# Two heads' wide score blocks issued as a pair of 64-row products

### Which function is being tuned?

```python
q = q * cos + _rotate_half(q) * sin
k = k * cos + _rotate_half(k) * sin
k = jnp.repeat(k, N_REP, axis=1)
...
scores = jnp.einsum('bhqd,bhkd->bhqk', q, k) / jnp.sqrt(jnp.float32(HEAD_DIM))
causal = jnp.tril(jnp.ones((S, S), dtype=bool))
scores = jnp.where(causal, scores, -jnp.inf)
attn = jax.nn.softmax(scores, axis=-1)
out = jnp.einsum('bhqk,bhkd->bhqd', attn, v)
```

### Which lines change?

The list of steps gives the maxima's units two at a time, ahead of the work that used to stand between them. Ahead of the first of the two, TensorE waits until both banks are free; the second waits for nothing. The products of units with one head (512 and 384 columns) read only that head's 64 rows of queries and keys, at row position 0 or 64 of the array. Units with two heads keep their 128 rows. What `max_evac` and `max_psum` count stays as it was.

```diff
--- before.py
+++ after.py
@@ -219,8 +219,8 @@
             for i in range(NM_):
                 if f is not None and i in STATS_AT:
                     out.append(("stats", 0, STATS_AT.index(i)))
-                if m is not None:
-                    out.append(("max", i // 6, i % 6))
+                if m is not None and i % 2 == 0:
+                    out += [("max", i // 6, i % 6), ("max", i // 6, i % 6 + 1)]
 
                 if t is not None and e is not None and i in LAST_QUAD_AT:
                     out.append(quad(NQ - 1, "_last")[LAST_QUAD_AT.index(i)])
@@ -353,15 +353,19 @@
                         pe.wait_ge(ones_loaded[par], 32)
                     if i % (6 * NU // 2) == 0:
                         pe.wait_ge(stacked[i // (6 * NU // 2)], 16 * STACKS * (m + 1))
-                    if not (first(m) and i < 3):
-                        pe.wait_ge(max_evac, NM_ * m + i - 2)
+                    if i % 2 == 0:
+                        if not (first(m) and i < 2):
+                            pe.wait_ge(max_evac, NM_ * m + max(i - 1, 0))
                     w, nh = (j + 1) * P, len(heads)
                     for x, a in enumerate(heads):
-                        last = nc.tensor.matmul(ps[:, MAXB + i % 3, x * w:(x + 1) * w], qs[par][:, n, j * P:(j + 1) * P],
-                                                kp[par][:, a, n // 2, 0:w], start=(x == 0), stop=(nh == 1))
+
+                        r = slice(64 * a, 64 * a + 64) if nh == 1 else slice(0, P)
+                        last = nc.tensor.matmul(ps[:, MAXB + i % 3, x * w:(x + 1) * w], qs[par][r, n, j * P:(j + 1) * P],
+                                                kp[par][r, a, n // 2, 0:w], start=(x == 0), stop=(nh == 1),
+                                                tile_position=(64 * a if nh == 1 else 0, 0))
                     if nh == 2:
                         diag = ps[:, MAXB + i % 3, 0:nh * w].rearrange("p (a k) -> p a k", k=w)[:, :, w - P:w]
-                        last = nc.tensor.matmul(diag, identb[:, 0, :], maskb[:], start=False, stop=True)
+                        last = nc.tensor.matmul(diag, identb[:, 0, :], maskb[:, :, :], start=False, stop=True)
                     last.then_inc(max_psum, 1)
                 elif what == "shift":
 
```

### What did one profiled run look like?

One profiled execution on the slowest core, in us unless ns is written; L12 is line 12 of the kernel. 1 busy time (PEld: TensorE's weight loads), 2 busy tenths in 40 slices (PEclk: granted clock), 3 DMA queues, 4 the chain that ended last, 5 costly groups with the idle time before them and its releaser, 6 DMA issues. The chain is left out here.

```text
span 1698.9 us, 26970 instructions
## 1 busy us (share of the span) xinstructions
PE 1535.0 (90%) x9768; PEld 1238.9 (73%) x9768; DVE 891.7 (52%) x2146; ACT 591.3 (35%) x1220; POOL 499.4 (29%) x375
## 2 busy tenths in 40 slices
PE   1589999999999689999999999966599999999997
PEld 1466666766765568878878888955488888888886
DVE  6586776677672356545465465565233333333332
ACT  0014444544456224232342242211233333333333
POOL 4332213212200034342353341201233333333332
PEclk9679999999999789999999999988799999999999
DMA  2553355236320324344343342010862222222221
GB/s 69 107 107 83 57 89 113 56 73 120 78 43 14 128 87 134 115 132 127 90 146 106 99 121 56 1 25 13 302 210 37 37 38 38 38 39 39 38 38 26
DMA packets 96239, 138.78 MB, mean 82 GB/s; under 512 B 10880, under 2 KB 61824, under 8 KB 96112
## 3 DMA queue, kind: packets, MB, share of 16 engines
q1 hardware_dynamic: 76720, 106.89, 23.7%
q0 software_dynamic: 19392, 30.16, 9.5%
HBM read 79.18 MB, written 57.28 MB: 80 GB/s over the span
## 5 line engine op out<-in xcount | busy, mean ns | idle before, releaser
L1890 PE MATMUL ps<-W,xT 128*128 x1206 | 318.0, 399 | 8.4 <-DMA W<-w_scratch 8.4
L459 ACT ACTIVATE prob<-ps 128x512 f32<-128x512 f32 x320 | 188.2, 601 | 211.5 <-PE ps L392 207.2
L1890 PEld LDWEIGHTS ps<-W,xT 128*128 128x128 f32 x1206 | 213.9, 190 | 43.6 <-issue 8.8
L1986 DVE TENSOR_TENSOR h<-sl,ps 128x256 f32<-128x256 f32 x201 | 84.7, 421 | 283.7 <-ACT sl L1956 283.7
L1865 POOL DMA_INDIRECT out<-yo,qs x67 | 106.4, 1588 | 307.4 <-ACT yo L1968 291.2
L360 PE MATMUL ps<-kp,qs 128*128 128x512 f32 (+3 forms) x512 | 172.0, 388 | 23.6 <-DMA kp<-qk_scratch 15.3
L540 DVE CUSTOM_DVE_ANT_0 ps<-ps,causal 128x512 f32<-128x512 f32 (+1 forms) x256 | 157.4, 637 | 53.1 <-PE ps L360 51.8
L1956 ACT ACTIVATE sl<-ps 128x256 f32<-128x256 f32 x201 | 77.5, 386 | 249.2 <-PE ps L1890 249.2
L360 PEld LDWEIGHTS ps<-kp,qs 128*128 128x128 f32 x512 | 95.8, 204 | 81.2 <-issue 43.8
L386 PE MATMUL ps<-qs,kp 128*128 128x512 f32 (+3 forms) x512 | 139.2, 337 | 1.8 <-DMA qs<-negT 1.8
L78 PE MATMUL ps<-W,hT 128*128 x402 | 129.6, 322 | 0.1
(11 more groups left out here) (262 smaller groups left out, 3537.0 us busy)
## 6 DMA issues: line engine op xcount, KB each, us to landing
W<-w_scratch SPq DMA_DIRECT2D x72, 256.0 KB, 5.8
qk_scratch<-qk SPq DMA_DIRECT2D x24, 512.0 KB, 2.8
qs<-qk_scratch SPq DMA_DIRECT2D x96, 128.0 KB
rt<-in_L_ffn_w SPq DMA_DIRECT2D x24, 384.0 KB, 3.8
w_scratch<-whi SPq DMA_DIRECT2D x24, 384.0 KB, 2.6
w_scratch<-wlo SPq DMA_DIRECT2D x24, 384.0 KB, 2.8
kp<-qk_scratch SPq DMA_DIRECT2D x96, 64.0 KB
x_sb<-in_L_attn_x POOLq DMA_DIRECT2D x8, 512.0 KB, 6.4
```

Of the source, the lines that this page charges most:

```text
L459: nc.scalar.activation(o, w, ACT.Exp, scale=HD ** -0.5).then_inc(exp_done, 1)
L1890: last = nc.tensor.matmul(ps[:, HB + s % 3, :], l, r, start=(n == 0), stop=(n == 5))
L1986: nc.vector.tensor_tensor(h32[s % 2], sl[s % 2], ps[:, HB + s % 3, 256:512], ALU.mult).then_inc(h_ready, 1)
```

### How long did it take before?

| | before |
|---|---|
| median time of 3 executions | 1699.92 us (1697.59 to 1702.62) |
| profiled execution, its time | 1700.72 us |
| its span in the trace | 1698.9 us |
| PE busy | 1535.0 us, 90% |
| DVE busy | 891.7 us, 52% |
| ACT busy | 591.3 us, 35% |
| products of the maxima, L360 | 512, 172.0 us busy |
| evacuations of the maxima, L540 | 256 instructions of two kinds, 157.4 us busy |

### What was expected?

The prediction took TensorE to bound the softmax attention: 26 us removed by overlap, 23 us added by shape changes, waits cancelling against saved entries, so about 3 us net gain. It forecast 1697 us, range 1678 to 1717.

### What happened to the run time?

Change in run time: +1.5%.

The changed kernel is slower: 1725.09 us (median of 4, 1722.65 to 1728.31) against 1701.27 us (median of 4, 1697.59 to 1703.2) for the kernel before. The ratio is 1.0152, with a 95% interval from 1.0121 to 1.0182, which is about 26 us; the two medians lie 24 us apart.

What follows compares the result with a forecast made beforehand.

Steps and rivals of the forecast that it cites:

- The bound: Softmax attention, first third of the kernel: TensorE limits, busy 97.16 of 100 us, so columns taken from it shorten the kernel.
- The overlap: Maxima's wide products: 128 pairs stream at once in the array's two halves; with perfect overlap 26 us would go.
- The price of a change of shape: Around each pair of maxima's products: entering and leaving cost 0.09 us each, 256 changes, 23 us added.
- The waits: Maxima's pairs need two of three banks free; the few more waits that show cancel against entries saved after short masking products.
- The way to the other side: Tighter banks stop TensorE 0.15 us at each of 192 pairs, 29 us, ending at 1726; slower by over 0.3%: 0.35.

### Why was the prediction wrong?

The forecast was 1697 us, a small gain; measured were 1725.09 us, which is outside its range. The loss of some 26 us has three causes. Giving the units in pairs behind a wait for two free banks costs 0.76% (13 us), shown by the kernel with the new order and 128-row products throughout (ratio 1.0076). TensorE's granted clock fell to half for some 6.8 us in each of five rounds, which costs 1.5 us a round, 7 to 8 us in all. It is read from the same 71 products at either clock: from the first evacuation of a round to the thirteenth it is 13.26 us with the clock at 0.74 and 11.78 us with it at 1.00. The borders of the 64-row form cost the rest, 6 to 10 us; that is a difference (the other half of the 1.52%, or 17 us in the trace, less the clock's 7 to 8), and no kernel measured it by itself over all rounds. In a full round at full clock it is 1.0 us.

- **The bound: this step failed for a part of the stage.** The forecast took TensorE as the limit of the whole softmax attention, from its busy share of 97.16 us in 100. For most of a round that holds: TensorE is busy for the whole of the 46.82 us from the thirteenth evacuation to the last one's. In the first twelve units, a quarter of the pairs, VectorE sets the pace, busy for 11.47 of 11.73 us:

```profile
228.15:239.88 11.73, 9.45 (x73) 6.26 (x73) 11.47 (x43) 3.87 (x7) 1.66 (x1) 1.00 0.77 105
239.88:286.70 46.82, 46.82 (x349) 33.46 (x347) 30.11 (x77) 23.20 (x40) 12.28 (x10) 1.00 0.36 83
```

  At full clock this stretch takes 11.77 to 11.78 us with 128-row pairs, with 64-row pairs, and with the wide products computed twice. Columns removed there gain nothing.
- **The overlap.** The forecast hoped for complete overlap, worth 0.23 us a pair of 512 columns and 0.17 us a pair of 384. It is complete: a 384-column pair holds the engine for 0.37 us, and a single such product, in the kernel with the 64 rows alone, for 0.37 us too. With 512 columns it is 0.43 us for either.
- **The price of a change of shape: this step failed by its size.** The forecast took 0.09 us for the way in from the values' product, and the same for the way out, 0.18 us a pair. The way in was right: the product before holds 0.32 us in place of 0.23. But a 64-row product of 384 columns holds 0.37 us where a 128-row one held 0.17, which is 0.20 us for the way out, and the 128-row product behind it holds 0.34 to 0.35 us in place of 0.24, another 0.10. Together it is 0.39 us against a gain of 0.17. Where the change of shape was there already, it costs little: from the start of the values' product of 384 columns, over the pair and an exponentials' product of 256 columns, to the start of the mask's product behind them it is 1.50 us with 64 rows and 1.48 with 128 (medians of seven places each). That is why the 128 pairs don't lose 128 x 0.2 us.
- **What the way out consists of.** In the kernel before, the weight load of the product behind a maximum starts as the maximum streams, at 323.58 us for a product at 323.80. In the changed kernel load and product both stand at 328.08 us:

```profile
323.58 0.19 PEld L386 LDWEIGHTS ps<-qs,kp 128*128 128x128 f32 x1
```

```profile
328.08 0.19 PEld L390 LDWEIGHTS ps<-qs,kp 128*128 128x128 f32 x1 [0.19 <-issue]
```

  The Trainium skill, in "TensorEngine Tiling (Array Packing)", under Key Properties, says that changing the tiling mode drains the engine. The trace agrees: nothing, not even the weight load, starts until 0.37 us after the pair's start, close to the end that the trace models for it (0.44 us).
- **The waits: this step failed.** The forecast saw that a pair needs two of three banks free, and let it cancel against an entry saved. It didn't cancel. With the new order and 128 rows the kernel lost 13 us, and 5 us when each unit waited for its own bank again, so the wait is 7 us and the list itself 5 us (0.44% and 0.32%). The idle time behind these numbers isn't their price. TensorE's products stood idle for the maxima's evacuation for 4.7 us before, for 18.1 us with the new order and 128 rows, and for 7.8 us with the wait for one bank, but with pairs in the first twelve units alone it was 17.2 us for a loss of 6. The forecast also took one number for another: of the 34.3 us and 60 times that it gave to weight loads, 29.6 us and 51 times are theirs, the rest the products'.
- **The way to the other side.** It was given as tighter banks alone, 0.15 us at each of 192 pairs, ending at 1726 us. The time came out there by coincidence: the wait for the banks gave a quarter of the loss (7 us of 26), and the shape changes, which that way had at a net gain of 3 us, and the clock gave more than half.
- **The clock** was in no step of the forecast, which left it at full speed in this stage, as in the kernel before. It isn't the main cause: with the first two head pairs of each batch as before, the clock stayed at 1.00 and 14 us were still lost. But at 7 to 8 us it is as large as the wait for the banks. What makes it fall stays open. It fell where TensorE had waited for VectorE, yet the kernel with pairs in the first two head pairs alone waits there in the same way, and its clock stayed at 1.00 in the fourth to the seventh round.

### What carries over to other kernels?

A pair of half-height products between full-height ones didn't pay here: the overlap was complete, yet the pair of 384 columns paid 0.39 us in and out for the 0.17 us that it saved. Beside products in another tiled shape it came out nearly even. Price a change of shape on both sides, with the product behind it. Whether packing pays over longer runs of such pairs wasn't tried. Taking two banks of three at once cost 7 us; where an order is changed for pairing, time the order alone first. A busy share averaged over a stage hides stretches in which another engine sets the pace: split the stage before counting what a faster engine gains, and price idle time by the length of the stretch it lies in.

### What wasn't expected of the hardware

- A pair of 64-row products in two banks takes exactly as long as one alone (0.37 us for 384 columns, 0.43 for 512), so the second is free, and the cost is at the borders.
- The cost at the border falls on the way out (0.20 and 0.10 us) rather than on the way in (0.09 us).
- The granted clock fell in a stage that had kept it at 1.00: 0.94 from 180 to 240 us in the changed kernel, with TensorE busy 0.20 us of the microsecond ahead of the fall near 310 us. With eight more products a batch in that place it was 1.00 from 180 to 240 us. It was also 1.00 from the fourth to the seventh round in a kernel without them, with pairs in each batch's first two head pairs only, so the added work isn't the only thing that holds it.
- Half the clock for 6.8 us cost 1.5 us, less than the 3.4 us that it would be with TensorE as the limit throughout (an estimate, half of 6.8), in a stretch where VectorE is busy for all but 0.26 us at full clock.
